# Attention and mixture-of-experts kernel: 4-byte masks and another order inside an attention step

### Which function is being tuned?

```python
x = L0_attn_x                                   # (8, 512, 128), 16 heads of width 8
xn = layernorm(x)
h = xn @ W1 + b1                                # q, k, v of each head
w = einsum('bhqd,bhkd->bhqk', q, k) / dk
mask = tril(ones((S, S)))
w = softmax(w * mask - (1.0 - mask) * 1e6)
attn = merge_heads(w @ v) @ Wp + bp
shared = ffn(xn, shared_gate, shared_up, shared_down)
routed = sum over 8 experts of ffn_e(xn) * comb[:, e]   # top 2 of softmax(xn @ gate_w.T), renormalised
out = x + attn + shared + routed
```

### What was edited?

The two mask matrices become float32r instead of bfloat16. They are built by GpSimd in a float32 scratch of 32 rows and copied to all four row groups by DMA, so eight copies take the place of six. The first value block (kb 0, 512 query columns) is made in two calls of 256 columns: the first half stays behind the first pair of scores, the second half stands behind the transpose of the maxima, ahead of block 3 and of the turn of the results. The misc fill of a step stands behind the fourth unit instead of the fifth, and value block 2 behind the fifth unit's masks, after the misc fill. ScalarE follows this order and copies `av_bank` out between the two narrow pairs of exponents, (10, 11) and (8, 9), instead of behind both.

```diff
-        ... + scored[4:10] + first_misc(s) + scored[10:12] + second_misc(s)
+        ... + scored[4:8] + first_misc(s) + scored[8:12] + second_misc(s)
...
-        mask_q = sb("mask_q", [P, P], BF16)
-        mask_k = sb("mask_k", [P, 2, P], BF16)
+        mask_q = sb("mask_q", [P, P], F32R)
+        mask_k = sb("mask_k", [P, 2, P], F32R)
...
+        mask_q_f = sb("mask_q_f", [ROWS, P], F32, attn)
+        mask_k_f = sb("mask_k_f", [ROWS, 2, P], F32, attn)
...
-                for j in range(1, HG):
-                    sp.dma_start(mask_q[ROWS * j:ROWS * (j + 1)], mask_q[0:ROWS]).then_inc(mask_ld, 16)
-                    sp.dma_start(mask_k[ROWS * j:ROWS * (j + 1)], mask_k[0:ROWS]).then_inc(mask_ld, 16)
+                for j in range(HG):
+                    sp.dma_start(mask_q[ROWS * j:ROWS * (j + 1)].bitcast(F32), mask_q_f[:]).then_inc(mask_ld, 16)
+                    sp.dma_start(mask_k[ROWS * j:ROWS * (j + 1)].bitcast(F32), mask_k_f[:]).then_inc(mask_ld, 16)
...
-            first_q, first_k = mask_q[0:ROWS], mask_k[0:ROWS]
+            first_q, first_k = mask_q_f[:], mask_k_f[:]
...
-            def values(n, kb):
+            def values(n, kb, part=slice(0, S)):
                 b, g = divmod(n, NG)
-                if kb == 0:
+                if kb == 0 and part.start == 0:
...
                     if kb == 0:
-                        src = probs[n % 2][:, j, :]
+                        dst, src = dst[:, part], probs[n % 2][:, j, part]
...
-                    ins = pe.matmul(dst, v_rows(b % 2, kb, g, j), src, start=(kb == 0 and n % GP == 0), ...)
+                    ins = pe.matmul(dst, v_rows(b % 2, kb, g, j), src, start=(kb == 0 and part.start == 0 and n % GP == 0), ...)
...
-            pe.wait_ge(mask_ld, 16 * 2 * (HG - 1))
+            pe.wait_ge(mask_ld, 16 * 2 * HG)
...
                 if valued:
-                    values(s - 1, 0)
+                    values(s - 1, 0, slice(0, S // 2))
...
                 if -1 <= s < GROUPS - 1:
                     turn_maxima(s + 1)
+                if valued:
+                    values(s - 1, 0, slice(S // 2, S))
+                    values(s - 1, 3)
                 if paired(s):
                     turn(s)
-                if valued:
-                    values(s - 1, 3)
...
                 if maxima:
                     max_masks(s + 2, 3)
-                if valued:
-                    values(s - 1, 2)
-                if maxima:
-                    max_scores(s + 2, 4)
-                if scored:
-                    scores(s, (10, 11))
-                if maxima:
-                    max_masks(s + 2, 4)
...
                 if s % 4 == 1 and s <= 25:
                     project_values((s + 3) // 4)
+                if maxima:
+                    max_scores(s + 2, 4)
+                if scored:
+                    scores(s, (10, 11))
+                if maxima:
+                    max_masks(s + 2, 4)
+                if valued:
+                    values(s - 1, 2)
...
                 if scored:
                     exponents(s, (4, 5))
-                if scored:
-                    exponents(s, (10, 11))
...
                 if s % 4 == 1 and s <= 25:
                     values_out((s + 3) // 4)
+                if scored:
+                    exponents(s, (10, 11))
+                if s >= 1 and s % GP == 0:
+                    results_out_of(s - 1)
...
                 if scored:
                     exponents(s, (8, 9))
-                if s >= 1 and s % GP == 0:
-                    results_out_of(s - 1)
```

More of the change, by code:

```diff
@@ L110, in score_fills @@
         scored = [("S", s, u) for u in (2, 3, 0, 1, 6, 7, 4, 5, 10, 11, 8, 9)] if s >= 0 else []
-        order += scored[0:4] + ([("m", s + 1)] if -1 <= s < GROUPS - 1 else []) + scored[4:10] + first_misc(s) + scored[10:12] + second_misc(s)
+        order += scored[0:4] + ([("m", s + 1)] if -1 <= s < GROUPS - 1 else []) + scored[4:8] + first_misc(s) + scored[8:12] + second_misc(s)
     return {tag: i for i, tag in enumerate(order)}
@@ L894, in values @@
                         src = probs_by_block[n % 2][:, 0, j, :]
-                    ins = pe.matmul(dst, v_rows(b % 2, kb, g, j), src, start=(kb == 0 and n % GP == 0), stop=(kb == 2), skip_group_check=True)
+                    ins = pe.matmul(dst, v_rows(b % 2, kb, g, j), src, start=(kb == 0 and part.start == 0 and n % GP == 0), stop=(kb == 2), skip_group_check=True)
                 if kb == 2:
```

### What does the profiler show before the change?

One profiled execution on the slowest core, in us unless ns is written; L12 is line 12 of the kernel. 1 busy time (PEld: TensorE's weight loads), 2 busy tenths in 40 slices (PEclk: granted clock), 3 DMA queues, 4 the chain that ended last, 5 costly groups with the idle time before them and its releaser, 6 DMA issues.

```text
span 568.7 us, 13505 instructions
## 1 busy us (share of the span) xinstructions
PE 508.9 (89%) x4296; PEld 326.4 (57%) x4297; DVE 387.2 (68%) x755; ACT 344.3 (61%) x775; POOL 331.6 (58%) x392
## 2 busy tenths in 40 slices
PE   8887999889998888888989798999899989999995
PEld 3333444434444443443434348988899889977773
DVE  7784568897888777777776236555566655548896
ACT  2024677776777777777766856555656555555542
POOL 5439543442467777777776733666576566584442
PEclk9785799998989999999987969999999999999998
DMA  5414433240211345613110111222222222334555
GB/s 161 152 63 148 137 126 140 83 151 2 76 58 43 110 160 195 188 49 127 50 38 30 53 49 57 69 60 65 58 69 68 59 68 67 116 98 118 163 162 148
DMA packets 53881, 54.51 MB, mean 96 GB/s; under 512 B 6064, under 2 KB 40560, under 8 KB 53584
## 3 DMA queue, kind: packets, MB, share of 16 engines
q1 hardware_dynamic: 49152, 44.43, 25.4%
q0 software_dynamic: 4544, 9.35, 5.1%
q10 hardware_dynamic: 144, 0.20, 0.1%
HBM read 20.77 MB, written 18.68 MB: 69 GB/s over the span
## 4 chain that ended last, share of the span: by engine, by line
PE 54%; DVE 12%; ACT 12%; issue 8%; DMA 4%; POOL 3%; another core or an unknown queue 3%; ACTq 1%; DVEq 1%; SPq 0%; POOLq 0%
PE av_bank L895 11%; PE av_bank L1072 8%; PE mx_pair L842 7%; ACT probs L1247 7%; DVE neg_max L1565 5%; PE st_banks L868 5%; PE mx_pair L1060 3%; DVE o_sb L1738 3%; PE mx_pair L1058 3%; PE mx_pair L1059 3%; PE st_banks L777 2%; DMA out<-o_sb 2%; POOL xn_rows L652 2%; PE st_banks L783 2%
## 5 line engine op out<-in xcount | busy, mean ns | idle before, releaser
L1565 DVE TENSOR_REDUCE neg_max<-mx_pair 128x2 f32<-128x256 f32 (+3 forms) x256 | 202.7, 822 | 71.4 <-PE mx_pair L852 67.0
L1247 ACT ACTIVATE probs<-st_banks 128x512 f32<-128x512 f32 (+1 forms) x384 | 181.0, 524 | 68.5 <-PE st_banks L868 63.3
L723 POOL DMA_INDIRECT y_tok<-y_sb,y_rows x78 | 77.9, 999 | 69.3 <-ACT y_sb L1367 49.7
L868 PE MATMUL st_banks<-q_st,k_st 32*128 32x128 f32 (+3 forms) x512 | 97.5, 411 | 14.1 <-ACT probs L1247 8.4
L895 PE MATMUL av_bank<-probs,v_wide 128*18 128x384 f32 (+3 forms) x1024 | 101.9, 473 | 5.8 <-ACT av_sb L1260 2.1
L842 PEld LDWEIGHTS mx_pair<-k_st,q_st 31*128 31x128 f32 x512 | 44.2, 194 | 104.3 <-issue 64.0
L842 PE MATMUL mx_pair<-k_st,q_st 31*128 31x256 f32 (+3 forms) x512 | 91.0, 400 | 13.2 <-DVE neg_max L1565 12.1
L647 POOL DMA_INDIRECT sorted_x<-xn_rows,slot_idx x64 | 63.0, 984 | 13.4 <-issue 12.8
L868 PEld LDWEIGHTS st_banks<-q_st,k_st 32*128 32x128 f32 x512 | 49.0, 194 | 28.6 <-ACT probs L1247 17.4
L606 POOL TENSOR_SCALAR_AFFINE_SELECT probs<-probs 128x1024 f32<-128x1024 f32 x32 | 34.8, 1086 | 51.6 <-ACT probs L1247 51.6
L1072 PE MATMUL av_bank<-edn,hidT 128*128 (+1 forms) x468 | 59.9, 277 | 4.4 <-ACT y_sb L1367 3.2
(11 more groups left out here) (205 smaller groups left out, 901.3 us busy)
## 6 DMA issues: line engine op xcount, KB each, us to landing
sorted_x<-zeros SPq DMA_DIRECT2D x13, 387.0 KB, 3.3
xg<-sorted_x SPq DMA_DIRECT2D x39, 129.0 KB
picked<-y_tok SPq DMA_DIRECT2D x16, 256.0 KB, 4.0
q_st<-q_hi SPq DMA_DIRECT2D x14, 256.0 KB
k_st<-k_hi SPq DMA_DIRECT2D x14, 256.0 KB
egu<-in_e_gu SPq DMA_DIRECT2D x2, 1408.0 KB
x_all<-in_x SPq DMA_DIRECT2D x8, 256.0 KB, 3.6
att_T<-a_T SPq DMA_DIRECT2D x8, 256.0 KB, 2.1
```

Source lines behind the costliest of these rows:

```text
L723: pool.indirect_dma_start(y_tok, bass.IndirectOffsetOnAxis(ap=y_rows[:, t, k:k + 1], axis=0), y_sb[t % 2][:, k, :], None).then_inc(y_st[t ...
L868: ins = pe.matmul(st_banks[:, i % 3, lo:lo + w], k_st[buf][32 * j:32 * j + 32, g, kb * P:(kb + 1) * P], q_st[buf][32 * j:32 * j + 32, g, k ...
L1247: act.activation(dst, src, ACT.Exp, scale=SCALE).then_inc(st_free, 1)
L1565: ins = dve.tensor_reduce(neg_max[:, g, h:h + 2, qb], mx_pair[i % 2][:, :, lo:lo + (qb + 1) * P], AX.X, ALU.max, negate=True)
```

### How long did it take before?

| what | value |
|---|---|
| median of three runs | 570.33 us |
| profiled execution, its own time | 570.63 us |
| its span in the trace | 568.7 us |
| TensorE busy, whole span | 508.9 us (89%) |
| VectorE, ScalarE, GpSimd busy | 387.2, 344.3, 331.6 us |
| exponents (L1247) between 90 and 330 us | 216 of 512 columns and 108 of 256, 12 to a step |
| TensorE busy, 200 to 250 us | 44.82 of 50 us |
| VectorE busy, 200 to 250 us | 38.00 of 50 us |
| ScalarE busy, 200 to 250 us | 37.33 of 50 us |
| granted clock, 200 to 250 us | 1.00 |

### Faster or slower?

Faster: a run takes 2.2% less time than it did.

| what | before | after |
|---|---|---|
| median of 26 runs | 569.92 us (563.54 to 577.13) | 565.94 us (550.94 to 574.64) |
| profiled execution, its span | 568.7 us | 562.5 us |
| its mean granted clock | 0.946 | 0.946 |
| TensorE busy | 508.9 us (89%) | 516.2 us (92%) |
| VectorE, ScalarE, GpSimd busy | 387.2, 344.3, 331.6 us | 387.4, 346.3, 330.8 us |

The ratio is 0.9777 (95% interval 0.9718 to 0.9837). It counts undisturbed runs alone, of the whole change only three (550.94 to 559.15 us), while the medians count all runs (565.94 / 569.92 = 0.993). Most of the spread follows the granted clock. The whole change was run once more, on one chip with two of its parts: 565.34 against 572.72 us, ratio 0.9887 (0.9834 to 0.9941). So it is faster, by about 1%; the 2.2% of the first ratio rests on its three fastest executions.

What follows compares the result with a forecast made beforehand. The prediction took the ring TensorE, PSUM bank, ScalarE (or VectorE) and back as the bound. About 0.35 us over 30 steps gave 570.3 - 10.5 + 0.5, about 560 us, with a range of 549 to 569 us.

Steps and rivals of the forecast that it cites:

- the hand-overs between TensorE and ScalarE: Between 60 and 330 us, places where ScalarE waits for TensorE's fixed order; shortening them gains about 0.35 us a step.
- the two halves: First value block between the first two score pairs: a half block of about 0.5 us; 0.3 to 0.4 us a step.
- the earlier copy of the results: At the first value block: removes its 0.27 us wait, counted within the 0.3 to 0.4 us a step.
- all that VectorE takes back: VectorE, with two buffers and turned results in every second step: 0.1 us a step taken off the gain.
- the moved projection: Behind the wide fourth unit, ScalarE's 0.52 us idle time before the projection is covered; 0.1 us a step counted.
- a new wait of 0.3 us between the narrow pairs: Value block 2, now between the narrow pairs, opens a wait of about 0.3 us there.
- The 4-byte format: Mask matrices in a 4-byte format: taken as neutral in the steps.
- The way to the other side: All six masks of 32 steps: 0.09 us exposed each costs 17 us; about 577 us with gains halved by VectorE.
- The wait of the value block for the copy of the results: First value block between the first two score pairs: its 0.27 us wait in one step is removed.
- The 0.5 us for two more mask copies: At the start: two more copies of about 0.6 us queued ahead of the first strips, counted as 0.5 us.

### Why the time came out as it did

**The range held, and the direction; the shares of the parts did not.** The prediction was 560 us (549 to 569), with a gain of 0.35 us in each of 30 steps, made by the hand-overs between TensorE and ScalarE. The whole change took 565.94 us against 569.92 us. At full clock its rounds of four steps took 33.38 us (34.12 us in a second execution) against 34.66 us before: 0.14 to 0.32 us a step. That the time fell into the range is in part luck: one part was priced too high, one too low, and the clock not at all.

**The main cause.** The new order around the fifth unit makes the gain: the projection behind the fourth unit, value block 2 behind the fifth unit's masks, the copy of the results between the narrow pairs. On one chip it alone took 560.77 us where the kernel before took 572.72 us; on another, 551.08 against 568.7 us. ScalarE's copies of projections and features, over four steps at full clock, in the kernel before and then with the new order alone:

```profile
L1192 ACT ACTIVATE k_lo<-st_banks,bqkv 128x512 f32<-128x512 f32 x1 | 0.7, 687 | 0.5 <-PE st_banks L777 0.5
L1192 ACT ACTIVATE q_lo<-st_banks,bqkv 128x512 f32<-128x512 f32 x1 | 0.7, 687 | 0.5 <-PE st_banks L777 0.5
L1199 ACT ACTIVATE v_wide<-st_banks 128x512 f32<-128x512 f32 x1 | 0.6, 639 | 0.5 <-PE st_banks L783 0.5
L1233 ACT ACTIVATE a_T<-st_banks 128x512 f32<-128x512 f32 x1 | 0.6, 597 | 0.3 <-PE st_banks L822 0.3
```

```profile
L1192 ACT ACTIVATE q_lo<-st_banks,bqkv 128x512 f32<-128x512 f32 x1 | 0.7, 688 | 0.0
L1192 ACT ACTIVATE k_lo<-st_banks,bqkv 128x512 f32<-128x512 f32 x1 | 0.7, 687 | 0.0
L1199 ACT ACTIVATE v_wide<-st_banks 128x512 f32<-128x512 f32 x1 | 0.6, 639 | 0.0
L1233 ACT ACTIVATE a_T<-st_banks 128x512 f32<-128x512 f32 x1 | 0.6, 597 | 0.0
```

The 1.8 us of idle time ahead of these copies went, and the four steps took 33.50 instead of 34.65 us. ScalarE's exponents fell from 20.6% of the chain of waits to 3.7% with this order alone. Which of its three moves makes how much was not run. The split of the first value block, with its second half and block 3 ahead of the turned results, gives a part back: with it the whole change took 565.34 us, and with the split alone undone 560.27 us, on the same chip.

**The step that failed first: what the split is worth.** The prediction put 0.3 to 0.4 us a step on the two halves, together with the earlier copy of the results. The split alone ran at a ratio of 0.9992 (0.9928 to 1.0055). On top of the new order it changed a round of four steps from 33.95 to 34.12 us on one chip (another execution of the whole change had 33.38 us). Compared step by step at full clock on that chip, against two kernels with the new order and no split, it saved 0.12 to 0.15 us a step up to about 160 us; from there on the two comparisons disagree, 0.08 us less and 0.06 us more. The wait it was aimed at did shrink: ScalarE's idle time ahead of the second pair went from 0.35 to 0.16 us. But TensorE then makes the half block and block 3 ahead of the turn of the results, and VectorE, which takes turned results in the middle of its maxima, waits for them: 9.4 us in all, against none with the split undone. Up to 140 us each of these waits is at most 0.3 us, from 158 us on 1.06 to 2.32 us, about where the saving ends. The prediction named the turned results, but put 0.1 us a step on all that VectorE takes back. VectorE's timeline after the change, and TensorE's behind it:

```profile
264.95 0.36 DVE L1576 RECIPROCAL inv_sum<-mx_pair 128x32 f32<-128x32 f32 x1 [1.26 <-PE mx_pair L854]
265.35 0.42 DVE L1580 TENSOR_TENSOR a_tok<-mx_pair,inv_sum 128x256 f32<-128x256 f32 x1
```

```profile
263.30 0.66 PE L915 MATMUL mx_pair<-ident,av_sb 128*128 128x128 f32 x4
...
265.82 0.44 PE L844 MATMUL mx_pair<-k_st,q_st 31*128 31x384 f32 x2 [0.61 <-DVE a_tok L1580]
```

VectorE sits 1.26 us ahead of the reciprocal, and TensorE's next maxima wait 0.61 us for the buffer that it frees. In this step the turn ends at 263.96 us by the trace and the reciprocal starts 0.99 us later; what holds it that long is not shown.

**The step that failed second: the order around the fifth unit.** The prediction gave the moved projection 0.1 us a step, since it set the 0.52 us ahead of the projection off against a new wait of 0.3 us between the narrow pairs. That wait came with 0.27 to 0.30 us, but in two of four steps only: ScalarE's idle time ahead of the narrow pairs grew from 0.4 to 0.6 us in four steps, against the 1.8 us that went. A round of four steps with it alone took 33.68 and 33.97 us against 34.66 us, 0.17 to 0.25 us a step, in the steps without a projection too (7.81 against 7.96 us). The earlier copy of the results, which the prediction had counted with the halves, is in this. Over 28 later steps that is 5 to 7 us of the 12 us measured on one chip. More came from the clock, early. In the second step GpSimd, busy with routing tables and normalised rows, brings the masked exponents late, and TensorE waits for it. The timeline of the kernel before, 40 to 68 us, then that of the kernel after, 38 to 64 us:

```profile
51.61 1.91 PE L895 MATMUL av_bank<-probs,v_wide 128*18 128x512 f32 x8 [1.84 <-POOL probs L600]
...
55.77 0.63 PE L895 MATMUL av_bank<-probs,v_wide 128*18 128x128 f32 x8 [1.08 <-POOL probs L606]
```

```profile
51.34 1.06 PE L897 MATMUL av_bank<-probs,v_wide 128*18 128x256 f32 x8
...
55.23 0.41 PE L897 MATMUL av_bank<-probs,v_wide 128*18 128x128 f32 x8 [0.70 <-POOL probs L608]
```

Here is what the clock did there (length of the stretch, TensorE busy, granted clock, DMA share, GB/s), before, after, and with the split undone:

```profile
50.00:60.00 10.00, 7.31 (x55) 0.50 0.25 41
60.00:70.00 10.00, 9.39 (x97) 0.84 0.31 112
```

```profile
50.00:60.00 10.00, 9.30 (x96) 0.78 0.36 73
60.00:70.00 10.00, 10.00 (x111) 1.00 0.37 144
```

```profile
50.00:60.00 10.00, 9.29 (x104) 0.97 0.50 130
```

A clock of 0.50 is 1.2 GHz and 1.00 is 2.4 GHz. Before, TensorE idled 1.84 and 1.08 us and stayed at the lower level all the way from 50 to 60 us; with the new order it was back at the upper one for most of that time. The second and third steps together took 25.6 us before, 19.8 us after and 19.3 us with the split undone. In the one profiled execution of each kernel, seven of the eight kernels with the new order took 19.0 to 19.8 us for them, the three without it 23.8 to 27.1 us. The eighth, the new order and the split with bfloat16 masks, took 24.2 us: TensorE was busy for 9.69 of the 10 us from 50 to 60 us, without an idle time above 0.31 us, and its clock stayed at 0.50. So the shorter waits alone do not explain the earlier rise; what does is open. The prediction did not look at these steps.

**What the sum left out: the granted clock.** Over all runs of the new order, the mean clock was below 0.942 in 28 of 42 runs with the split (median 0.9345) and in 2 of 32 without it (median 0.9515; 0.938 over the 51 runs of the kernel before on three chips). On one chip it was 0.927 to 0.957 with the split and 0.942 to 0.962 with the split undone, and at the same clock the two take the same time: 560.3 us at 0.956 with it, 559.0 us at 0.959 and 561.5 us at 0.951 without. The whole change at 0.932 took 567.4 us. So the 5 us that the split costs go with the clock. The number of instructions makes little of it: two half calls in the old place ran at 0.940 to 0.960 and took 1.4 us more than one call. TensorE was not idler with the split either: between 60 and 120 us, at a clock of 1.00 in both profiles, it was busy for 59.23 of 60 us in the whole change and for 56.98 us with the split undone. Why the moved work lowers the clock stays open; the falls were not tied to single waits.

After the change the clock was 0.77 between 200 and 210 us, and the longest idle time of TensorE in the 10 us before was 0.82 us. The Trainium skill, page "TensorE: Matmul & The Clock Gate", section "A second HAM failure mode: psum-queue depth-cycling", tells of a kernel that cycles through PSUM banks, in which TensorE's short idle times between groups of matmuls are enough to move the clock between its levels. The trace agrees in that the clock fell behind short idle times; the difference between the two kernels does not follow from it, as the one with the lower clock idled less.

**What was right.** The 4-byte format was taken as neutral in the steps, and so it was. The way to the other side, 0.09 us exposed at each mask, did not come; its 577 us hold the gains whole (570.3 + 17 - 10.5), and with the gains halved, as it was told, they would be 582 us. Nor are the 318 ns that it took for a 4-byte matmul of 128 columns the price of the format: those of the maxima's scores, also of 4 bytes, took 221 ns before. The format alone took 568.55 us against 568.7 us, and the new order took the same time with either format (560.27 and 560.77 us). The weight load of the masks grew from 94 to 191 ns, but it runs while the scores' matmuls run, and a round of four steps went from 34.66 to 34.53 us with the format alone. The Trainium skill, page "TensorE: Matmul & The Clock Gate", section "Weight-path perf modes — Fast Weight Load (FWL) and DoubleRow", says that the fast weight load is on for 128 weights of an input type other than FP32. The two load times of the masks, 94 ns in bfloat16 and 191 ns in float32r, agree with that. The wait of the value block for the copy of the results went, as forecast: 2.1 us in eight places before, none after. The 0.5 us for two more mask copies can't be seen: the first copy of the maxima came at 30.04 us with them, and at 29.40 to 30.26 us without, on the same chip.

### What carries over to other kernels?

When one engine runs a fixed order against several partners, follow what is moved to all of them: filling one partner's wait (ScalarE's) may push back what another (VectorE) needs next, and the gain comes back as a new wait. Undo each part of a change that has several on the same chip: here one part made the gain and another returned five microseconds of it. Count TensorE's granted clock as a term of its own, and look at the first steps apart, where it may be low for other reasons.

### What was not expected?

Two orders of the same work differ by 0.017 in their median granted clock. In ten runs of the whole change on one chip, from 0.957 down to 0.927 the time rose from 561.7 to 572.6 us, 3.6 us for 0.01; by that, 0.017 is an estimated 6 us, more than the split's hand-overs gave.
